# A fused macaron block on eight cores: first job in halves, heads regrouped over the last four runs, new instruction order

## The chip, the cores and the metric
The kernel runs on the 8 cores of one Trainium2 chip. All cores run the same program on different rows, nothing is exchanged between them, and the time is the device time of the slowest core, in microseconds (us). Each core has five engines with queues of their own: TensorE (PE, matmul; its weight loads are PEld), VectorE (DVE), ScalarE (ACT), GpSimd (POOL) and SyncE (SP, which issues all DMAs here). They meet only at semaphores.

## The reference
The input is one sequence of 2048 tokens of 128 channels:

```python
x = x + 0.5 * ffn(layernorm(x))     # token-shift FFN: sigmoid(xr Wr) * (relu(xk Wk)^2 Wv)
x = x + attn(layernorm(x))          # 16 heads of 64, causal softmax over all 2048 tokens, then @ w_o
x = x + 0.5 * ffn(layernorm(x))

# attention
a = einsum('nhtd,nhsd->nhts', q, k) / 8;  a = where(t < s, -inf, a);  a = softmax(a, axis=3)
y = einsum('nhts,nhsd->nthd', a, v);  return y.reshape(...) @ w_o
# ffn
x_prev = x shifted by one token;  xr = mu_r*x + (1-mu_r)*x_prev;  xk = mu_k*x + (1-mu_k)*x_prev
```

## The kernel before, in words
**Tiling.** The 2048 tokens are 16 blocks of 128 (`NB`). Every core computes the first FFN and the keys and values for all tokens, but the queries only of 16 tokens (`OWN`) in each block: 256 query tokens a core. A block's queries are a "run"; a run with its 16 heads has 256 columns. Each core also needs the token before each of its runs (for the shift of the second FFN); these 16 extra tokens times 16 heads are 256 further columns.

**The first stage** goes in four jobs of four blocks (job 0 to 3). A job is: statistics of the layer norm on DVE (`stats.a`, lines 845 and 850), the power -1/2 on POOL (`rstd.a`, lines 1041 and 1045), scaling (`scale.a`, line 866, on ACT for jobs 2 and 3), transposes on PE (`T1`, line 537), an eviction on ACT (`xT`, line 708), then matmuls `K` (line 561), `R` (line 566) and `V` (line 573), and the update of x on DVE. Jobs 0 and 1 multiply by weights into which the mix factors have been folded on ACT (`wmix`). Job 0's slab comes in two DMAs of two blocks each, but its statistics, its power and its scaling are taken for all four blocks at once. Then a second layer norm, a transpose (`T2`) and the folded query projections `Q` (line 607).

**Attention** works in groups of query columns, at most 512 (one PSUM bank) wide. A pass over the keys (`piece`, line 619, read by DVE at line 938) finds each column's greatest score; `neg` and `row` carry it, negated, into row 0 of the queries by way of PE, ACT and one DMA of SP (line 487). Then for every block of 128 keys there is a *unit*: three `scores` matmuls (lines 643 to 645), perhaps a mask on DVE (`edge`, line 957), two exponentials on ACT (lines 793 and 794), the low part of the split probabilities on DVE and POOL (`low_p`, lines 964 and 1090), and three `av` matmuls (lines 654, 655, 658). A unit's width is the number of query columns that still see that block.

Before the change the nine groups are: six of two runs each with all heads (runs 0 to 11); the *joined* group (the 256 extra columns, and heads 0 to 7 of runs 14 and 15); runs 12 and 13 with all heads; and last, runs 14 and 15 with heads 8 to 15.

**The end.** `oproj` (line 688) multiplies the sums of each head by the folded output weights in six uses of two or three heads; DVE takes the reciprocals (line 993) and adds each head, scaled, to one of two accumulators (lines 1007 and 1010), which are added at line 1013. The earlier half of the tokens goes another way (`early`, line 668). The second FFN runs as jobs 4 and 5 of 128 tokens; job 5 needs the whole sum.

**The order.** Each engine's program is a written list of step names (`PROGRAMS`); an engine does its list strictly in order, and semaphore waits hold it at a step. `warm` steps are matmuls whose result nothing reads; `WARM` says how many each step has.

## Time and profile before

| | us |
|---|---|
| median of 3 runs | 190.94 (190.76 to 191.24) |
| the profiled execution, its own time | 190.92 |
| its span, first to last instruction (core 1, the slowest) | 189.1 |
| spans of the eight cores | 188.0 to 189.1 |
| PE busy | 179.7 (95%), 1041 matmuls |
| DVE busy | 148.6 (79%) |
| ACT busy | 119.0 (63%) |
| POOL busy | 88.0 (47%) |

The table is read against the rows further down: a share over the whole span is a mean over stages, and the stages differ. The granted TensorE clock was 0.997 to 1.000 on all cores, so it needs no correction. In the timeline a matmul's duration includes its passage through the array; what a matmul costs the engine is the distance from its start to the next one's start. An fp32 matmul counts as two records (x6 for three matmuls).

### The profile page before, as it was taken

The numbers are of one execution on the slowest core, as the hardware profiler recorded it, in microseconds if no ns is written. First come the engines' busy times: TensorE is split into PE (matmuls) and PEld (weight loads), VectorE is DVE, ScalarE is ACT, GpSimd is POOL, SyncE is SP. The second block draws the span as 40 slices with busy tenths as digits, with TensorE's granted clock in tenths as the row PEclk, the third lists the DMA queues.
The fourth block names the chain that finished last, engine by engine and source line by source line (L and its number), as shares of the span: only waits on it lengthen the run. The fifth ranks groups of instructions, "written<-read, shape, count | busy, mean of one in ns | idle before, by whom it ended". The sixth has DMA issues, their size and how long they took to land.

```text
span 189.1 us, 3852 instructions; the slowest of 8 cores (188.0 to 189.1 us)
## 1 busy us (share of the span) xinstructions
PE 179.7 (95%) x1041; PEld 148.1 (78%) x1041; DVE 148.6 (79%) x437; ACT 119.0 (63%) x294; POOL 88.0 (47%) x135
## 2 busy tenths in 40 slices
PE   7879999998999999999999999999999999999973
PEld 2348878786689888788878888889998888999843
DVE  1496698999989979899999999888787566761862
ACT  3317876655486965868676747585778596864222
POOL 2569351710552966425473434244447455652310
PEclk9999999999999999999999999999999999999999
DMA  5990000000000000000002000051000003200000
GB/s 73 303 324 9 5 0 0 7 0 0 0 5 8 0 0 3 0 7 4 3 0 55 0 0 9 4 84 29 5 0 1 0 3 61 30 5 0 2 0 28
DMA packets 3391, 5.06 MB, mean 27 GB/s; under 512 B 1150, under 2 KB 2220, under 8 KB 3116
## 3 DMA queue, kind: packets, MB, share of 16 engines
q1 hardware_dynamic: 3372, 4.83, 10.4%
q8 instruction: 9, 0.15, 0.3%
q14 instruction: 10, 0.08, 0.2%
HBM read 4.53 MB, written 0.14 MB: 25 GB/s over the span
## 4 chain that ended last, share of the span: by engine, by line
PE 82%; DVE 5%; issue 4%; DMA 2%; ACT 2%; POOL 2%; POOLq 0%; SPq 0%; DVEq 0%; ACTq 0%
PE ps L658 9%; PE ps L619 9%; PE ps L643 9%; PE ps L644 9%; PE ps L645 9%; PE ps L654 9%; PE ps L655 9%; PE ps L607 5%; PE ps L566 3%; PE ps L561 3%; DMA xk<-x_slab 2%; PE ps L573 2%; PE ps L668 2%; PE ps L529 1%; DVE xn L866 1%
## 5 line engine op out<-in xcount | busy, mean ns | idle before, releaser
L1090 POOL TENSOR_TENSOR p_parts<-prob,p_parts 128x192 fp32r<-128x192 f32 (+9 forms) x88 | 60.1, 687 | 72.0 <-ACT p_parts L794 71.4
L793 ACT ACTIVATE prob<-ps 128x512 f32<-128x512 f32 (+8 forms) x88 | 46.6, 530 | 30.7 <-PE ps L645 11.8
L938 DVE TENSOR_REDUCE most<-ps 128x1 f32<-128x512 f32 (+3 forms) x86 | 51.6, 611 | 6.1 <-PE ps L619 4.4
L794 ACT ACTIVATE p_parts<-ps 128x512 fp32r<-128x512 f32 (+8 forms) x88 | 46.8, 531 | 0.0
L964 DVE TENSOR_TENSOR p_parts<-prob,p_parts 128x320 fp32r<-128x320 f32 (+8 forms) x76 | 35.7, 489 | 8.1 <-ACT p_parts L794 8.0
L654 PE MATMUL ps<-p_parts,vh 128*128 128x512 f32 (+8 forms) x88 | 31.9, 362 | 0.0
L643 PE MATMUL ps<-qh,xh 128*128 128x512 f32 (+8 forms) x88 | 31.8, 361 | 0.0
L658 PE MATMUL ps<-p_parts,vh 128*128 128x512 f32 (+8 forms) x88 | 31.4, 357 | 0.2 <-POOL p_parts L1090 0.2
L655 PE MATMUL ps<-p_parts,vl 128*128 128x512 f32 (+8 forms) x88 | 31.4, 356 | 0.0
L644 PE MATMUL ps<-qh,xl 128*128 128x512 f32 (+8 forms) x88 | 31.2, 354 | 0.0
L645 PE MATMUL ps<-ql,xh 128*128 128x512 f32 (+8 forms) x88 | 31.1, 354 | 0.0
L658 PEld LDWEIGHTS ps<-p_parts,vh 128*128 128x128 f32 x88 | 16.5, 188 | 3.2 <-POOL p_parts L1090 0.8
L619 PE MATMUL ps<-xh,qh 128*128 128x512 f32 (+3 forms) x52 | 18.6, 367 | 0.0
L643 PEld LDWEIGHTS ps<-qh,xh 128*128 128x128 f32 x88 | 16.6, 188 | 2.5
L655 PEld LDWEIGHTS ps<-p_parts,vl 128*128 128x128 f32 x88 | 16.6, 188 | 2.3
L644 PEld LDWEIGHTS ps<-qh,xl 128*128 128x128 f32 x88 | 16.6, 189 | 2.3
L645 PEld LDWEIGHTS ps<-ql,xh 128*128 128x128 f32 x88 | 16.6, 188 | 2.3
L654 PEld LDWEIGHTS ps<-p_parts,vh 128*128 128x128 f32 x88 | 16.6, 188 | 2.1
L957 DVE TENSOR_TENSOR ps<-ps,mask_k 128x16 f32<-128x16 f32 (+3 forms) x33 | 9.4, 294 | 6.5 <-PE ps L645 6.1
L619 PE MATMUL ps<-xhp,qh 128*128 128x512 f32 (+3 forms) x34 | 13.5, 402 | 0.9 <-issue 0.7
L529 PE MATMUL ps<-warm_in 128*128 128x512 bf16 x42 | 11.8, 429 | 1.3 <-POOL warm_in L1017 1.3
L607 PE MATMUL ps<-xq,fq 128*128 128x68 f32 (+1 forms) x96 | 12.5, 275 | 0.2 <-issue 0.2
(125 smaller groups left out, 249.0 us busy)
## 6 DMA issues: line engine op xcount, KB each, us to landing
wqk<-w_qk SPq DMA_DIRECT2D x1, 1024.0 KB, 8.1
wvo<-w_vo SPq DMA_DIRECT2D x1, 1024.0 KB, 10.2
wqd<-lines SPq DMA_DIRECT2D x4, 256.0 KB, 3.9
xk<-x_slab SPq DMA_DIRECT2D x3, 256.0 KB, 4.8
xk<-x_slab SPq DMA_DIRECT2D x2, 128.0 KB, 3.5
xo<-xk SPq DMA_DIRECT2D x16, 8.0 KB
wf<-w_ffn SPq DMA_DIRECT2D x1, 192.0 KB, 4.4
wqd<-lines SPq DMA_DIRECT2D x1, 128.0 KB, 4.0
```

The source lines that it names most:

```text
L619: pe.matmul(bank[:, 0:keys], qh[:, at_columns(m, tile * TB, (tile + 1) * TB)], x, start=True, stop=True).then_inc(s_mx, 1)
L643: pe.matmul(bank[:, off:end], xh[:, keys], qh[:, at], start=True, stop=False)
L644: pe.matmul(bank[:, off:end], xl[:, keys], qh[:, at], start=False, stop=False)
L645: pe.matmul(bank[:, off:end], xh[:, keys], ql[:, at], start=False, stop=True).then_inc(s_sc, 1)
L654: pe.matmul(to, vh[:, j, :], ph[:, n % NP, off:end], start=n == FIRST[m], stop=False)
L655: pe.matmul(to, vl[:, j, :], ph[:, n % NP, off:end], start=False, stop=False)
L658: pe.matmul(to, vh[:, j, :], pl[:, n % NP, off:end], start=False, stop=n == LAST[m])\
L793: act.activation(prob[:, n % NE, off:end], bank, ACT.Exp, scale=SCALE)
L794: act.activation(ph[:, n % NP, off:end], bank, ACT.Exp, scale=SCALE).then_inc(s_ex, 1)
L938: dve.tensor_reduce(most[:, m % 2, tile, part:part + 1], ps[:, mx_bank((step, n)), 0:keys], AX.X, ALU.max).then_inc(s_rd, 1)
L964: dve.tensor_tensor(pl[tile], prob[whole], ph[tile].bitcast(F32), ALU.subtract).then_inc(s_pd, 1)
L1090: pool.tensor_tensor(pl[tile], prob[whole], ph[tile].bitcast(F32), ALU.subtract).then_inc(s_pp, 1)
```

## The change
Four things are changed.

1. *First job in halves.* Statistics, power, scaling, transposes and eviction of job 0 are done for two blocks, then for the other two (`first`, `power`, `whiten`, and a branch in `T1` and `xT`). POOL now builds the masks ahead of the first power instead of behind it. `wmix` is two steps, and `K` needs only the first of them. `WARM` has 30 matmuls in place of 42: 18 in place of 25 ahead of the first transposes, 4 in place of 7 ahead of the first `K`.
2. *Groups.* The joined group holds heads 8 to 11 of runs 12 to 15 (64 columns a run); the next group holds heads 0 to 7 of runs 12 to 15, and the last heads 12 to 15 of runs 12 to 15. The number of columns over all units stays 36,992. There are 90 units (88 before), 36 of them with a mask step (32 before), 86 pieces as before with 38,144 key columns (37,888 before).
3. *Masks and copies.* Tiles of the last and the joined group mix two runs, so two further masks of 144 columns are made at the second `masks` step. The copies of the query projection for the last four runs come in 25 parts instead of 21.
4. *Output heads.* `OP_HEADS` is 3, 3, 3, 3, 2, 2 in place of 3, 3, 2, 2, 3, 3, and only the last four heads wait for the last group (the last eight before).

```diff
-WARM = [13, 2, 3, 4, 3, 3, 4, 3, 2, 2, 3]
+WARM = [12, 2, 2, 2, 2, 2, 2, 2, 2, 2]
-GROUPS += [JOINED, (NB - 4, NB - 2, 0, H), (NB - 2, NB, HH, H)]
+HL = 3 * H // 4
+LAST_GROUP = (NB - 4, NB, HL, H)
+GROUPS += [JOINED, (NB - 4, NB, 0, HH), LAST_GROUP]
-OP_HEADS = [range(0, 3), range(3, 6), range(6, 8), range(8, 10), range(10, 13), range(13, 16)]
+OP_HEADS = [range(0, 3), range(3, 6), range(6, 9), range(9, 12), range(12, 14), range(14, 16)]
-        warm warm warm warm warm T1 warm warm K R T1 V K R G T1 V T1 warm T2 G Q K R Q V T2 Q K piece
+        warm warm warm warm T1 warm warm K R T1 V K R V T1 G T1 T2 G Q K R Q V T2 Q K piece piece Q
...
@@ pe, step T1
+                    if n == 0:
+                        pe.wait_ge(s_xn0, 1)
+                        for i in range(2):
+                            mm = pe.transpose(bank[:, i * TB:i * TB + TB], xn[:, 0, i, :], ident[:, :])
+                        mm.then_inc(s_t10, 1)
+                        bank = take(FIRST_BANK, s_xT, 1)
                     pe.wait_ge(*scaled("a", n))
@@ act, step xT
+                    if n == 0:
+                        act.wait_ge(s_t10, 1)
+                        act.activation(xkT[:, 1:1 + 2 * TB], ps[:, ffn_bank("T1", 0), 0:2 * TB], ACT.Copy)
+                        act.wait_ge(s_t1, 1)
+                        act.activation(xkT[:, 1 + 2 * TB:1 + 4 * TB], ps[:, FIRST_BANK, 2 * TB:4 * TB], ACT.Copy)\
+                            .then_inc(s_xT, 1)
@@ dve
+                elif step == "first":
+                    dve.wait_ge(d_half[n], 16)
+                    for i in (2 * n, 2 * n + 1):
+                        mm = dve.bn_stats(bn[:, 0, 0, i, :], xk[:, i, :])
+                    mm.then_inc(*((s_bn["a"], 1) if n else (s_bn0, 1)))
+                    dve.wait_ge(s_bn["a"] if n else s_bn0, 1)
+                    for i in (2 * n, 2 * n + 1):
+                        mm = dve.bn_aggr(mv[:, 0, 0, i, :], bn[:, 0, 0, i, :])
+                    mm.then_inc(*((s_mv["a"], 1) if n else (s_mv0, 1)))
+                elif step == "whiten":
+                    dve.wait_ge(s_rs["a"] if n else s_rs0, 1)
+                    for i in (2 * n, 2 * n + 1):
+                        mm = dve.tensor_scalar(xn[:, 0, i, :], xk[:, i, :], mv[:, 0, 0, i, 0:1], rs[:, 0, 0, i:i + 1],
+                                               ALU.subtract, ALU.mult)
+                    mm.then_inc(*((s_xn["a"], 1) if n else (s_xn0, 1)))
@@ dve, second masks step
+                        dve.tensor_scalar(later[:, 0:1], tab[:, 3:4], TB * HH // 2, TB, ALU.is_ge, ALU.mult)
+                        dve.tensor_scalar(later[:, 1:2], tab[:, 3:4], TB * HH // 2, TB, ALU.is_lt, ALU.mult)\
+                            .then_inc(s_later, 1)
+                        dve.wait_ge(s_later, 1)
+                        dve.tensor_scalar(later[:, :], later[:, :], tab[:, 2:3], None, ALU.add).then_inc(s_later, 1)
+                        dve.wait_ge(s_later, 2)
+                        for order in range(2):
+                            dve.tensor_scalar(mask_2[:, order, :], count[:, 0:TB + OWN], later[:, order:order + 1], FAR,
+                                              ALU.is_gt, ALU.mult)
@@ pool
+                if step == "power":
+                    half = slice(2 * n, 2 * n + 2)
+                    pool.wait_ge(s_mv["a"] if n else s_mv0, 1)
+                    pool.tensor_scalar(ve[:, 0, 0, half], mv[:, 0, 0, half, 1], EPS, None, ALU.add)\
+                        .then_inc(*((s_ve["a"], 1) if n else (s_ve0, 1)))
+                    pool.wait_ge(s_ve["a"] if n else s_ve0, 1)
+                    pool.tensor_tensor(rs[:, 0, 0, half], ve[:, 0, 0, half], minus_half[:, half], ALU.pow)\
+                        .then_inc(*((s_rs["a"], 1) if n else (s_rs0, 1)))
```

The order at the start of DVE's list, before (BN_STATS and BN_AGGR are the statistics of job 0, xn its scaling; then the statistics of jobs 1 and 2):

```order
L845 BN_STATS bn<-xk 128x6 x4
L850 BN_AGGR mv<-bn 128x2 x4
L866 TENSOR_SCALAR xn<-xk,mv,rs 128x128 x4
L845 BN_STATS bn<-xk 128x6 x4
L850 BN_AGGR mv<-bn 128x2 x4
```

And after, the same place:

```order
L908 BN_STATS bn<-xk 128x6 x2
L912 BN_AGGR mv<-bn 128x2 x2
L908 BN_STATS bn<-xk 128x6 x2
L912 BN_AGGR mv<-bn 128x2 x2
L918 TENSOR_SCALAR xn<-xk,mv,rs 128x128 x4
L880 BN_STATS bn<-xk 128x6 x4
```

Job 0's statistics are now aggregated two blocks at a time; both halves' statistics stand ahead of the scaling of either half.

The middle of DVE's list after the change, between the eighth use of `Q` and the end of the fourth group's maxima (ql is the low part of the queries, later, wqk and xm are the mask steps, most a reduction of a piece):

```order
L985 TENSOR_TENSOR ql<-ps,qh 128x3x4x16
L985 TENSOR_TENSOR ql<-ps,qh 128x48 x4
L985 TENSOR_TENSOR ql<-ps,qh 128x3x8
L1001 TENSOR_REDUCE most<-ps 128x1
L963 TENSOR_SCALAR later<-tab 128x1
L964 TENSOR_SCALAR later<-tab 128x1
L967 TENSOR_SCALAR later<-later,tab 128x2
L970 TENSOR_SCALAR wqk<-zo,later 128x144 x2
L972 TENSOR_SCALAR xm<-zo,tab 128x1024
L998 TENSOR_TENSOR ps<-ps,mask_q 128x16
L1001 TENSOR_REDUCE most<-ps 128x1 x2
```

And before, around the same mask step, which stood later, in the next group:

```order
L957 TENSOR_TENSOR ps<-ps,mask_k 128x256
L938 TENSOR_REDUCE most<-ps 128x1 x2
L935 TENSOR_TENSOR ps<-ps,mask_q 128x16
L938 TENSOR_REDUCE most<-ps 128x1
L911 TENSOR_SCALAR xm<-zo,tab 128x1024
L938 TENSOR_REDUCE most<-ps 128x1 x2
L964 TENSOR_TENSOR p_parts<-prob,p_parts 128x320
```

The mask step grew by five instructions and moved ahead of the fourth group's `neg`. Of the copies of `Q`, the one with heads 8 to 10 (the first three rows of the fence after the change) has three parts more than before, and the next one, with heads 11 to 13, four more.

The end of PE's list before, from the last `av` unit on (fo,zo is `oproj`, two records a head, here as instructions; xn, xd and kact are the second FFN):

```order
L654 MATMUL ps<-p_parts,vh 128x128
L655 MATMUL ps<-p_parts,vl 128x128
L658 MATMUL ps<-p_parts,vh 128x128
L688 MATMUL ps<-fo,zo 128x129 x8
L537 MATMUL ps<-ident,xn 128x128
L537 MATMUL ps<-ident,xn 128x16
L561 MATMUL ps<-xd,wmix 128x128 x2
L529 MATMUL ps<-warm_in 128x512 x2
```

And after:

```order
L683 MATMUL ps<-p_parts,vh 128x64
L684 MATMUL ps<-p_parts,vl 128x64
L687 MATMUL ps<-p_parts,vh 128x64
L717 MATMUL ps<-fo,zo 128x129 x4
L550 MATMUL ps<-warm_in 128x512 x4
L566 MATMUL ps<-ident,xn 128x128
L566 MATMUL ps<-ident,xn 128x16
L590 MATMUL ps<-xd,wmix 128x128 x2
```

Eight heads stood behind the last unit, now four do, and three more (9 to 11) stand just ahead of the last four `av` units.

## Rows read from the trace of the kernel before

**Rows 1.** The page's slices of the span in tenths, PE and DVE.
```profile
PE   7879999998999999999999999999999999999973
DVE  1496698999989979899999999888787566761862
```

**Rows 2.** Stretches: us, each engine's busy time (instructions), granted clock, DMA share, GB/s.
```profile
28.00:40.00 12.00, 11.55 (x88) 9.83 (x87) 11.15 (x40) 7.42 (x18) 5.72 (x7) 1.00 0.01 3
...
50.00:60.00 10.00, 9.97 (x62) 8.67 (x60) 8.88 (x31) 7.19 (x24) 4.53 (x4) 1.00 0.03 6
...
80.00:110.00 30.00, 30.00 (x138) 24.54 (x137) 28.47 (x57) 21.01 (x44) 14.71 (x21) 1.00 0.05 11
...
177.30:189.10 11.80, 7.22 (x45) 5.28 (x44) 6.19 (x28) 3.07 (x13) 1.61 (x3) 1.00 0.04 11
```

**Rows 3.** Timeline of the start: start us, us, engine, line, operation, idle before.
```profile
3.15 0.48 DVE L845 BATCH_NORM_STATS2 bn<-xk 128x6 f32<-128x128 f32 x2 [3.15 <-DMA xk<-x_slab]
5.91 0.48 DVE L845 BATCH_NORM_STATS2 bn<-xk 128x6 f32<-128x128 f32 x2 [2.27 <-DMA xk<-x_slab]
7.21 1.04 POOL L1045 TENSOR_TENSOR rs<-ve,minus_half 128x4 f32<-128x4 f32 x1
8.28 1.98 DVE L866 TENSOR_SCALAR xn<-xk,mv,rs 128x128 f32<-128x128 f32 x4 [1.48 <-POOL rs L1045]
10.40 0.63 PE L537 MATMUL ps<-ident,xn 128*128 128x128 f32 x4 [1.79 <-DVE xn L866]
10.87 1.67 PE L529 MATMUL ps<-warm_in 128*128 128x512 bf16 x7
12.38 1.88 PE L561 MATMUL ps<-xkT,wmix 128*128 128x512 f32 x4
12.91 1.11 DVE L866 TENSOR_SCALAR xn<-xk,mv,rs 128x128 f32<-128x128 f32 x4 [0.29 <-POOL rs L1045]
```

**Rows 4.** Timeline between the first K and the first piece, ACT and PE.
```profile
21.53 1.64 ACT L701 ACTIVATE xn<-xk,nmr,rs 128x128 f32<-128x128 f32 x4
23.55 1.07 ACT L766 ACTIVATE fq<-ps 128x512 f32<-128x512 f32 x2
26.78 1.53 PE L607 MATMUL ps<-xq,fq 128*128 128x68 f32 x12 [0.25 <-issue]
34.99 0.53 PE L619 MATMUL ps<-xhp,qh 128*128 128x128 f32 x2 [0.45 <-issue]
```

**Rows 5.** DVE's groups by shape: xcount, busy us, mean ns, idle before.
```profile
L911 DVE TENSOR_SCALAR xm<-zo,tab 128x1024 f32<-128x1024 f32 x1 | 1.3, 1303 | 0.0
L924 DVE TENSOR_TENSOR ql<-ps,qh 128x24 fp32r<-128x24 f32 x6 | 1.1, 189 | 0.0
```

**Rows 6.** PE's timeline: first matmul of a 256- and a 128-column unit, and what follows.
```profile
173.59 0.28 PE L654 MATMUL ps<-p_parts,vh 128*128 128x256 f32 x1
...
173.94 0.22 PE L643 MATMUL ps<-qh,xh 128*128 128x128 f32 x1
...
174.22 1.20 PE L668 MATMUL ps<-zq,fo 128*128 128x144 f32 x8
```

**Rows 7.** PE's timeline: three heads of oproj, and what follows.
```profile
164.10 0.83 PE L688 MATMUL ps<-fo,zo 128*128 128x129 f32 x6
164.69 0.36 PE L643 MATMUL ps<-qh,xh 128*128 128x256 f32 x1
```

**Rows 8.** Timeline of the end, on ACT, PE and DVE.
```profile
177.40 0.22 ACT L820 ACTIVATE zo<-ps 128x64 f32<-128x64 f32 x1 [1.01 <-PE ps L658]
177.72 2.02 PE L688 MATMUL ps<-fo,zo 128*128 128x129 f32 x16 [0.36 <-issue]
178.45 0.17 DVE L993 RECIPROCAL rz<-ps 128x2 f32<-128x2 f32 x1 [0.33 <-PE ps L688]
181.54 0.29 DVE L1013 TENSOR_TENSOR xo<-xo,odd 128x128 f32<-128x128 f32 x1
183.73 0.30 PE L537 MATMUL ps<-ident,xn 128*128 128x128 f32 x1 [0.20 <-DVE xn L866]
```

More of the change, by code:

```diff
@@ L205 @@
     "sp": """
-        row row own sums row line row sums own row spread row own sums sums line spread line spread row
-        sums line row spread line own spread out out
+        own row sums row own row own sums line spread sums row sums line spread row row line row sums
+        line own spread line row spread spread out out
     """,
@@ L929, in _ @@
                     if edge < k0 + keys:
-                        dve.wait_ge(s_mask, 2 if ahead(m, tile) else 1)
+                        kind = mask_kind(m, tile)
+                        dve.wait_ge(s_mask, 1 if kind == "own" else 2)
                         start = max(edge, k0)
-                        mask = (mask_e if ahead(m, tile) else mask_q)[:, start - edge:k0 + keys - edge]
+                        mask = {"own": mask_q, "ahead": mask_e, "early first": mask_2[:, 0, :],
+                                "late first": mask_2[:, 1, :]}[kind][:, start - edge:k0 + keys - edge]
                         own = ps[:, mx_bank((step, n)), start - k0:keys]
```

187 lines of the change are left out of this document (104 added, 83 removed).

## The prediction
> **What bounds the kernel now.** I read the slices of the span first [rows 1]. PE stands at 9 from the third slice to the last but two, and DVE is at 9 or just under it in the first half. The table of stretches says the same in numbers [rows 2]: from 50 us on PE is busy to within 0.03 us, and in 80 to 110 us DVE is busy 28.47 of 30. So PE sets the pace, with DVE close behind; what the change adds to PE there lasts, and what it adds to DVE is free only while DVE's small slack holds. Two places are set by latency. At the start PE stands 1.79 us for the scaling of job 0 [rows 3], and at the end (177.3 to 189.1 us) nobody is busy for long: 7.22 us of 11.8 on PE [rows 2]. The change works on both ends and pays in the middle.
>
> The profiled execution took 190.92 us, 1.8 more than its span of 189.1, and lies 0.02 under the median of the runs (190.94). The sum below is made against 190.92.
>
> **The start.** The first half of job 0's slab is read at 3.15 us and the second at 5.91 [rows 3]; the DMA order is not changed. Before, DVE took 0.48 for the second half's statistics and then aggregated four blocks, POOL's power ran from 7.21 to 8.25, the scaling from 8.28 to 10.26 (0.5 a block, beside POOL's mask work), and PE transposed from 10.40; seven warm matmuls followed, 1.51 us from 10.87 to 12.38, so K started at 12.38 [rows 3].
>
> Now the masks are made before the first power, during the wait for the DMA, where POOL has nothing to do. DVE aggregates the second half by about 6.65. The first half is scaled from there (its power is done by about 5.2) in about 0.55, at 0.28 a block, which is what job 1's scaling cost without the mask work beside it (1.11 for four [rows 3]). The second half's power I put at 0.7 for two columns (1.04 for four [rows 3]): 7.0 to 7.75. Its scaling ends at 8.35, the transposes run at 8.4, the four warm matmuls at 1.51/7 = 0.216 each end at 9.55, and the eviction of 256 columns ends before that. K starts at 9.6 in place of 12.4: 2.8 us earlier. If the power of two columns costs as much as four, 2.45 earlier.
>
> Not all of it lasts. PE's list from K to the third transpose has no waits to lose, but job 3's scaling on ACT (1.64 us from 21.53 [rows 4]) now follows the eviction of job 2: third transpose ends at 19.6, eviction 0.5, scaling 1.64, so job 3's transposes start at 21.8. ACT copies two tiles of 512 columns in 1.07 us [rows 4]; it now evicts G (1.07), the transposes of job 3 (one tile, 0.5) and T2 (two tiles and a small part, 1.2), 2.75 us in all behind the scaling's end at 21.75, and the first Q starts at 24.4 to 24.5; before, at 26.78 [rows 4]: 2.4 gained at best. From there to the first piece both lists hold the same work; ACT has one copy of values (0.6) more in front of the Q it waits for, of which I let 0.2 show. First piece at 32.8 in place of 34.99 [rows 4]: **2.2 us gained**.
>
> **The queue of DVE behind it.** From 28 us DVE is nearly full: 11.15 of 12 us, then 8.88 of the ten from 50 [rows 2]. The mask step was 1.30 us [rows 5]; it gains two masks of 144 columns (0.3 each) and three tiny operations (0.15 each), 1.05 in all, and stands now in the same stretch as the last uses of Q, which have seven extra small parts less three saved ones, 4 x 0.189 [rows 5] = 0.75. That is 1.8 us more where DVE had 1.12 us of idle time before. PE waits for DVE at pieces (two banks) and at Q (two banks). I charge **0.5**; the ends are 0 (all in the slack) and 1.8 (none).
>
> **Work on PE.** Columns are equal, but widths differ. A 256-column matmul costs (173.94 - 173.59)/3 = 0.117 us, a 128-column one (174.22 - 173.94)/3 = 0.093 [rows 6]: half the columns save a fifth. No row shows 64 or 80 columns; the bounds are 0.093 (a floor) and 0.047 to 0.058 (in proportion), and I take the nearest row, 0.093. A unit has six matmuls. Joined group: 304, 288, 144 become 240, 160, 80: -0.061 x 6 = -0.4. The next group gains units of 384 (0.176, in proportion to 256) and 128: 0.269 x 6 = +1.6. The last: two of 256 become 192 and 64: -0.036 x 6 = -0.2. Sum **+1.0** (+0.5 at the lower bound). Pieces: 256 more key columns, **+0.1**. Output heads: three heads cost 164.69 - 164.10 = 0.59 [rows 7], 0.197 each. Twelve instead of eight now stand in the full part: 4 x 0.197 = **+0.8**.
>
> The Trainium skill has a rule on this in "TensorE: Matmul & The Clock Gate", "Wait — 56ns, not 53.3ns?": start to start is the columns over the clock plus about 2.5 ns, with a floor near 25 ns. By it a 128-column matmul would cost 56 ns and a 64-column one 29, and the sum would be under the lower bound. The trace disagrees here (93 ns at 128 columns), so I stay with the rows.
>
> **The end.** Before: the last unit ends at 177.3; the copy of the sums starts at 177.40; PE does eight heads from 177.72; DVE starts at 178.45 and is then busy with eight accumulations, two reciprocals and the scaling of job 4 until the two accumulators are added at 181.54 to 181.83; job 5's transpose is at 183.73 [rows 8]. From the last unit's end to that sum is 4.5 us. Now heads 9 to 11 are accumulated while the last units run. From the unit's end: copy (128 columns) 0.3, PE, first reciprocal at +1.2; the scaling of job 4 (0.6) falls into that wait; two heads (0.55), reciprocal, two heads (0.55), sum done at +3.05. **-1.45 us**. What is late next: job 4's transposes are held by four warm matmuls, so K and R of job 4 end at about +4.4, and job 5's transpose is due at +4.9 (1.9 after the sum, as before). It fits by 0.5 us. Two more DVE masks stand before the last units, and the last unit's low part queues on DVE behind job 4's statistics; that is inside the rounding while PE has four units left to do.
>
> **Sum.** -2.2 + 0.5 + 1.0 + 0.1 + 0.8 - 1.45 = -1.25. 190.92 - 1.25 = **189.7 us**. With terms between their bounds this case covers 188.9 to 190.6.
>
> **Rivals.**
> *All of the start survives.* The order is written anew for these lists, and PE lost nothing behind DVE before, though DVE was 95% busy [rows 2]. Then 2.75, not 1.7, is kept, and small units cost +0.5: -2.75 + 0.5 + 0.1 + 0.8 - 1.5 = -2.85, **188.1 us**. Against it: the chain over ACT worked out above.
>
> *DVE becomes the bound.* One mechanism: between the first piece and the end of the joined group DVE gets the masks (1.05), the Q parts (0.75), the joined group's extra mask parts (0.4) and the next group's four edges for two (0.3 there, as they are half as wide), with their waits about 2.9 us, against 1.53 us of idle time in 80 to 110 [rows 2]. It decides as soon as PE reaches pieces before DVE has freed a bank, from about 50 us on. If nothing is absorbed, that stretch ends 2.9 - 2.2 = 0.7 later than before, the work behind it adds 1.6 - 0.2 + 0.8 = 2.2, the end gives 1.45: +1.45, **192.4 us**. Against it: PE waited nowhere in that stretch before, with DVE as full.
>
> *The clock.* Ahead of the first transposes stand 18 warm matmuls in place of 25; they end near 6.9 us, and up to 9.6 PE does little. The granted clock stays at full (2.4 GHz) in every stretch read [rows 2], and the warm matmuls after an idle 1.79 us still ran at 0.216 us for 512 columns [rows 3], the full-speed pace. If it falls to 1.2 GHz here, a climb costs what twice the pace costs over some 3 us of work, about 1.6 us: -1.25 + 1.6 = +0.35, **191.3 us**.
>
> The page "TensorE: Matmul & The Clock Gate", "What's actually happening", of the Trainium skill says that the chip halves the clock after an idle window and gives it back after a busy one. The idle spans here are no longer than the one in [rows 3] that left the pace whole, so I give it little.
>
> **How the numbers follow.** Forecast 0.56; all of the start survives 0.20; DVE the bound 0.13; the clock 0.06; anything else, near no change, 0.05. A measurement here can tell about 0.3%, 190.4 to 191.5. Of the forecast's case 0.84 lies below that, with the second case 0.67 faster; same 0.09 + half of the clock's case + the rest and a sliver of DVE's, 0.16; slower 0.17. The range reaches from just under the second case to short of the third: 188.0 to 191.9; the likeliest case's own is 188.9 to 190.6.
>
> **What would show it.** K's first matmul near 9.6 us and the first piece near 32.8. PE's timeline from 50 us on: no idle time where the forecast holds, gaps before pieces and Q between 54 and 66 us, released by DVE, where DVE is the bound. The end of the last unit near 177.5. Matmuls of 64 columns at 0.09 apart. From the last unit's end to the sum of the accumulators 3.05 us, to job 5's transpose 4.9. Wrong would be: the last unit ending past 178.5, a granted clock under 1 before 30 us, or a tail in which the gap from the last unit to the sum stays over 4 us.

## The result, and the profile after

The changed kernel took 194.64 us in the median of four runs (193.36 to 195.51), against 191.06 for the kernel before on the same chip: a ratio of 1.0177, 95% interval 1.0144 to 1.0211. It is slower, by 1.4 to 2.1%; the forecast was 189.7 us with a range of 188.0 to 191.9, and the time lies outside it. The profiled execution took 193.36 us with a span of 191.6. In some executions of any of these kernels, the kernel before among them, two or more cores of one half of the chip show a granted clock of 0.82 to 0.86 and the time is 207 to 213 us: these are left out of all times, counts and ratios below, and the ratios leave out besides every run more than 1.5% above its kernel's fastest, so that they can hide a fall.

The cores do not agree with one another any more, and that is the first thing to read. Of the changed kernel, each core's span and its mean granted TensorE clock:

```profile
core 3: 188.1 us, clock 1.000
core 4: 189.1 us, clock 0.996
core 5: 191.6 us, clock 0.982
core 6: 187.9 us, clock 1.000
```

Seven cores end at 187.1 to 189.1 us, one at 191.6, and that one had a clock of 0.982. In the four runs one or two cores each showed this (6 of 32 core-executions with a clock under 0.985, in the median 192.6 us), and the others' median is 188.15. The eight cores of the kernel before have a median of 188.3 and a slowest of 189.1. The sum promised 189.1 - 1.25 = 187.85 for the slowest core; the slowest core that did not fall stood at 188.5 to 189.4 in the four runs. So even without a fall the gain was not there, and the time is set by the core that fell.

Where it fell is in the page's slices (of 4.8 us each), PE and its granted clock:

```profile
PE   7999599999899999999999999999999999999974
...
PEclk9999957999999999999999999999999999999999
```

In the fifth slice PE is at 5, in the sixth the clock is at 5, in the seventh at 7, and from there on at 9. [Rows 1] show PE at 9 in the fifth slice before. Two timelines of PE over the same place, first core 5, then core 0, where the clock stayed whole (L566 the transposes of jobs 2 and 3, L626 G, L610 the second transposes, L636 Q, L590 K):

```profile
19.35 1.16 PE L626 MATMUL ps<-wkd,wqd 64*128 64x128 f32 x16
22.52 0.63 PE L566 MATMUL ps<-ident,xn 128*128 128x128 f32 x4 [2.02 <-ACT xn L730]
...
25.57 2.83 PE L636 MATMUL ps<-xq,fq 128*128 128x68 f32 x12
28.19 2.02 PE L590 MATMUL ps<-xm,wf 128*128 128x512 f32 x2
```

```profile
21.92 0.63 PE L566 MATMUL ps<-ident,xn 128*128 128x128 f32 x4 [1.22 <-ACT xn L730]
...
23.27 1.16 PE L626 MATMUL ps<-wkd,wqd 64*128 64x128 f32 x16 [0.29 <-ACT xkT L744]
24.41 1.53 PE L636 MATMUL ps<-xq,fq 128*128 128x68 f32 x12
25.77 1.07 PE L590 MATMUL ps<-xm,wf 128*128 128x512 f32 x2
```

Every core stands idle ahead of job 3's transposes: 1.22 us on seven, 2.02 on core 5. Behind it the same matmuls take 2.83 in place of 1.53 us and 2.02 in place of 1.07. In stretches (us, PE's busy time and count, granted clock), core 5 and then core 0:

```profile
20.00:24.00 4.00, 1.89 (x20) 1.00 0.03 7
24.00:32.00 8.00, 8.00 (x44) 0.57 0.00 0
32.00:40.00 8.00, 7.53 (x56) 1.00 0.01 2
```

```profile
22.00:30.00 8.00, 7.71 (x68) 1.00 0.01 2
```

44 matmuls in eight busy microseconds, where core 0 did 68. The granted clock of 0.57 is a mean over 2.4 GHz at first and 1.2 GHz from about 24.5 to 31.5 us. The first piece ran at 36.47 us on core 5 and at 32.63 on core 0, and this difference of 3.8 us is still there at the end (191.6 and 187.7). Of it 0.6 us is there at job 3's transposes (22.52 and 21.92), from the longer wait; the fallen clock made the way from there to the first piece 13.95 us long in place of 10.71, which is 3.2 us. By their mean clocks two of the six fallen cores spent some 7 us at 1.2 GHz ((1 - 0.982) x 191.6 x 2 = 6.9) and four some 10 us (clocks of 0.972 to 0.974).

Why core 5 stood 0.8 us longer is read from the chain of waits, where `DMA wqk<-w_qk` has 5% of the span, and from POOL, DVE and ACT on that core:

```profile
15.01 1.89 POOL L1136 TENSOR_TENSOR wqd<-wqk 128x1024 f32<-128x1024 f32 x1 [2.02 <-DMA wqk<-w_qk]
16.86 2.34 POOL L1136 TENSOR_TENSOR wkd<-wqk 128x1024 f32<-128x1024 f32 x1
...
20.54 0.16 DVE L924 SCALAR_TENSOR_TENSOR nmr<-mv,rs 128x4 f32<-128x4 f32 x1 [1.76 <-POOL rs L1117]
...
20.73 1.65 ACT L730 ACTIVATE xn<-xk,nmr,rs 128x128 f32<-128x128 f32 x4 [0.74 <-DVE nmr L924]
```

The load of wqk (1 MB) landed 10.5 us after its issue; on the other cores 7.8 to 9.5, and 7.4 to 11.0 before. POOL's two differences wait for it, job 3's power stands behind them, and job 3's scaling behind that. On the other seven cores the scaling waits only for ACT's own queue, as the change has put it behind job 2's eviction: that is the 1.22 us.

### The profile page after: what moved, and what is told of

Same layout as the page of the kernel before. It is cut to its first block, busy times and chain, and to the rows that moved or that the text cites. A ratio compares the mean times of both kernels' runs of the same rounds, so it can differ in the third digit from the quotient of the medians.

```text
span 191.6 us, 3899 instructions; the slowest of 8 cores (187.1 to 191.6 us)
## 1 busy us (share of the span) xinstructions
PE 182.6 (95%) x1041; PEld 150.8 (79%) x1041; DVE 149.7 (78%) x455; ACT 121.2 (63%) x305; POOL 89.3 (47%) x139
## 4 chain that ended last, share of the span: by engine, by line
PE 78%; DMA 5%; POOL 4%; issue 4%; DVE 3%; ACT 2%; SPq 2%; POOLq 0%; ACTq 0%
PE ps L648 9%; PE ps L672 9%; PE ps L673 9%; PE ps L674 9%; PE ps L687 9%; PE ps L683 9%; PE ps L684 9%; PE ps L636 6%; DMA wqk<-w_qk 5%; PE ps L697 2%; PE ps L590 2%; PE ps L602 1%; POOL wkd L1136 1%; POOL rs L1117 1%; PE ps L717 1%
## 5 line engine op out<-in xcount | busy, mean ns | idle before, releaser
L1162 POOL TENSOR_TENSOR p_parts<-prob,p_parts 128x192 fp32r<-128x192 f32 (+10 forms) x90 | 59.5, 665 | 72.9 <-ACT p_parts L831 72.5
L830 ACT ACTIVATE prob<-ps 128x512 f32<-128x512 f32 (+9 forms) x90 | 46.9, 521 | 31.1 <-PE ps L674 10.0
L831 ACT ACTIVATE p_parts<-ps 128x512 fp32r<-128x512 f32 (+9 forms) x90 | 46.8, 520 | 0.0
L1027 DVE TENSOR_TENSOR p_parts<-prob,p_parts 128x320 fp32r<-128x320 f32 (+9 forms) x78 | 35.6, 465 | 7.8 <-ACT p_parts L831 7.6
L683 PE MATMUL ps<-p_parts,vh 128*128 128x512 f32 (+9 forms) x90 | 32.6, 363 | 0.0
L672 PE MATMUL ps<-qh,xh 128*128 128x512 f32 (+9 forms) x90 | 32.4, 360 | 0.0
L684 PE MATMUL ps<-p_parts,vl 128*128 128x512 f32 (+9 forms) x90 | 31.9, 354 | 0.0
L687 PE MATMUL ps<-p_parts,vh 128*128 128x512 f32 (+9 forms) x90 | 31.7, 352 | 0.1
L673 PE MATMUL ps<-qh,xl 128*128 128x512 f32 (+9 forms) x90 | 31.7, 353 | 0.0
L674 PE MATMUL ps<-ql,xh 128*128 128x512 f32 (+9 forms) x90 | 31.7, 352 | 0.0
L636 PE MATMUL ps<-xq,fq 128*128 128x68 f32 (+1 forms) x96 | 14.0, 294 | 0.0
L636 PEld LDWEIGHTS ps<-xq,fq 128*128 128x128 f32 x96 | 13.3, 208 | 0.7 <-issue 0.2
## 6 DMA issues: line engine op xcount, KB each, us to landing
wqk<-w_qk SPq DMA_DIRECT2D x1, 1024.0 KB, 10.5
```

Source lines behind the costliest of these rows:

```text
L636: mm = pe.matmul(bank[:, i * width:(i + 1) * width], fq[:, h, :], xq[:, b0:b1, :].rearrange("c r p -> c (r p)"), start=True, stop=True)
L672: pe.matmul(bank[:, off:end], xh[:, keys], qh[:, at], start=True, stop=False)
L673: pe.matmul(bank[:, off:end], xl[:, keys], qh[:, at], start=False, stop=False)
L674: pe.matmul(bank[:, off:end], xh[:, keys], ql[:, at], start=False, stop=True).then_inc(s_sc, 1)
L683: pe.matmul(to, vh[:, j, :], ph[:, n % NP, off:end], start=n == FIRST[m], stop=False)
L684: pe.matmul(to, vl[:, j, :], ph[:, n % NP, off:end], start=False, stop=False)
```

## The experiments

All spans and times are compared with the kernel before, run beside them (191.0 to 191.1 us in each set). "Fallen" is a core with a mean clock under 0.985 (about 6 us or more at 1.2 GHz), "short" one from 0.985 to 0.996. Of the kernel before no core fell in 928 core-executions, and seven are short. The changed kernel itself was run only in its own four executions, not beside the experiments, so a difference between its 6 of 32 and the count of a variant also holds whatever differs between chips.

| run | median us | ratio to before, 95% | fallen | short |
|---|---|---|---|---|
| the change | 194.64 | 1.0177 (1.0144 to 1.0211) | 6 of 32 | 0 |
| e1_fill | 190.95 | 0.9993 (0.9968 to 1.0017) | 0 of 96 | 4 |
| e2_scale_early | 196.94 | 1.0286 (1.0246 to 1.0327) | 32 of 48 | 10 |
| e3_before_gap | 192.00 | 1.0049 (1.0029 to 1.0069) | 0 of 80 | 0 |
| e4_warm25 | 191.26 | 0.9986 (0.9956 to 1.0015) | 2 of 80 | 0 |
| e5_both_fills | 191.03 | 0.9994 (0.9979 to 1.0009) | 0 of 88 | 0 |
| e6_scale_right | 196.58 | 1.0280 (1.0247 to 1.0314) | 20 of 40 | 5 |
| e7_before_long_gap | 194.42 | 1.0198 (1.0164 to 1.0232) | 1 of 32 | 18 |
| e8_old_start | 193.54 | 1.0132 (1.0111 to 1.0153) | 2 of 40 | 14 |
| e9_wvo_later | 191.16 | 0.9997 (0.9973 to 1.0021) | 1 of 80 | 10 |
| e10_fill_wvo_later | 190.36 | 0.9972 (0.9956 to 0.9988) | 0 of 96 | 1 |
| e11_new_start_only | 191.34 | 1.0014 (0.9991 to 1.0037) | 0 of 64 | 1 |
| e12_new_start_wvo_later | 190.50 | 0.9976 (0.9951 to 1.0000) | 0 of 96 | 1 |
| e13_neg_first | 190.91 | 0.9989 (0.9968 to 1.0011) | 0 of 96 | 20 |
| e14_before_wvo_later | 190.89 | 1.0009 (0.9974 to 1.0045) | 0 of 96 | 4 |
| e15_neg_update_first | 190.34 | 0.9968 (0.9957 to 0.9979) | 0 of 96 | 0 |

**The idle, or the warm matmuls that were taken away?** Theory A: the fall comes from the idle ahead of job 3's transposes. Theory B: it comes from the shorter warm-up. The first expectation names a third, C: the chip lowers some core's clock whatever is run. Four kernels are set against them.

e1_fill puts a warm step of five matmuls into the idle of the changed kernel.

```diff
-        warm warm warm warm T1 warm warm K R T1 V K R V T1 G T1 T2 G Q
+        warm warm warm warm T1 warm warm K R T1 V K R V T1 G warm T1 T2 G Q
```

> The changed kernel with one warm step of five matmuls (about 1.08 us) put between G and job 3's transposes, where PE stood idle 1.22 us on seven cores and 2.02 us on core 5. Theory A (that idle stretch, in a part of the list with no warm matmuls, lets the clock fall on some cores): no core falls below a mean clock of 0.99 outside the last ten us, and the slowest core takes what undisturbed cores took, 187.1 to 189.1 us of span, so 189.5 to 190.5 us, ratio to before 0.993 to 0.998. Theory B (the fall comes from the fewer warm matmuls ahead of job 0, or from any total of activity in the first 10 us): cores fall as before, 193 to 195 us. Theory C (the chip lowers the clock of some core whatever is run, as a disturbance): 193 to 195 us too.

No core of 96 fell, against 6 of 32, and the time is the kernel's before (the 189.5 to 190.5 us expected with it did not come). The filled place on core 0:

```profile
20.77 1.25 PE L550 MATMUL ps<-warm_in 128*128 128x512 bf16 x5
22.05 0.63 PE L566 MATMUL ps<-ident,xn 128*128 128x128 f32 x4
```

The transposes start when they did: 2.9 us behind those of job 2, as on core 0 of the change (22.05 - 19.15 and 21.92 - 19.00). In the profiled run core 2 fell for a short time at another idle, ahead of job 1's transposes (slab 1 landed late), with a clock of 0.57 from 14 to 18 us:

```profile
13.90 0.72 PE L566 MATMUL ps<-ident,xn 128*128 128x128 f32 x4 [1.99 <-DVE xn L901]
14.42 1.92 PE L602 MATMUL ps<-wf,kact 128*128 128x128 f32 x8
```

e2_scale_early was to remove the idle by doing job 3's scaling earlier on ACT (the edit shown), and with it its `shift` on DVE and its power on POOL.

```diff
-        wmix xT wmix relu xT tanh scale relu tanh xT scale G xT T2
+        wmix xT wmix relu xT tanh scale relu tanh scale xT G xT T2
```

> The changed kernel with job 3's power on POOL ahead of the two subtractions that wait for the 1 MB weight load, the bias of the scaling on DVE ahead of job 0's update, and job 3's scaling on ACT ahead of the eviction of job 2, as it stood in the kernel before. No warm matmul is added. Theory A: the idle stretch ahead of job 3's transposes goes from 1.22 to 2.02 us down to under 0.5, no core falls, and the first piece comes up to 0.8 us earlier: 189.0 to 190.3 us. Theories B and C: cores fall as in the changed kernel, 193 to 195 us. If A holds, whether it beats the filled gap tells what the idle stretch cost by itself, beside the clock.

The expectation missed: the edit made a larger idle two steps further on, and two thirds of the cores fell. DVE's shift stood in front of job 0's update and held it, and beside POOL's differences the shift took 1.85 us and the update's sum 1.75, where they take 0.16 and 0.69. The kernel did worse than the change, but as a longer idle it speaks for A. It ran on the same chip beside e1_fill, where no core is in the column "fallen", and that is against C. Core 0:

```profile
21.30 0.66 PE L566 MATMUL ps<-ident,xn 128*128 128x128 f32 x4
25.36 1.08 PE L610 MATMUL ps<-ident,xv 128*128 128x128 f32 x4 [3.41 <-issue]
```

e3_before_gap makes the change's idle in the kernel before, where all 25 warm matmuls are kept, by swapping one `scale` and one `xT` in ACT's list.

> The kernel before with one exchange on ACT: the eviction of job 2 ahead of the scaling of job 3, as the changed kernel has it. Theory A: job 3's transposes come 0.6 to 0.9 us later, PE idles there about 0.6 to 1.2 us, and if such a stretch alone is enough the clock falls on a core in some executions (192 to 195 us); if it has to be longer or stand where less warm work precedes, the time is 191.0 to 192.0 us with the clock whole. Theory B and C: no fall more than in the kernel before, 191 to 192 us.

An idle of 1.42 us on all eight cores of the profiled run, no fall in 80 core-executions, 0.9 us more. e4_warm25 gives the changed kernel its 25 warm matmuls back (`WARM = [12, 9, ...]`) and leaves the order.

> The changed kernel with 25 warm matmuls ahead of the first transposes in place of 18, as before. Theory A: the gap ahead of job 3's transposes is untouched or only shifted, and cores fall as in the changed kernel: 193 to 196 us. Theory B: no core falls, 190.5 to 191.5 us (the first transposes some 0.8 us later, as the warm matmuls end later).

The idle stayed (1.22 us on seven cores, 1.50 on one), and 2 cores of 80 fell. Fewer cores fell than in the change, as B says, but some still did. It need not be the warm-up as such: K starts 1.2 us later on the median core, and a late wqk is then less late against it. That this is why falls became rare is argued and not shown; e9_wvo_later below bears on it.

**A longer idle in the old kernel.** e7_before_long_gap moves the scaling behind G's eviction as well.

```diff
-        wmix xT relu xT tanh scale relu tanh scale xT G xT T2
+        wmix xT relu xT tanh scale relu tanh xT G scale xT T2
```

> The kernel before, with its 25 warm matmuls and its old start, and ScalarE's scaling of job 3 put behind job 2's eviction and behind job 0's gate eviction: idle ahead of job 3's transposes of about 2.5 us, where one place less gave 1.4 us and no fall in 80 core-executions. Theory A: the clock falls on most cores, to half for some 8 us, and the slowest core is at 193 to 195, 4 us above the kernel before and not 1.1 us more than the shorter gap. Theory B (the warm matmuls protect): no fall, 193.1 (192.0 and the 1.1 us of more idle).

The idle is 2.38 us on every core, and in the profiled run four cores of eight lost the clock at it, with 25 warm matmuls and the old start. Core 0 kept it, core 4 did not (24 to 30 us: busy, count, clock):

```profile
25.37 0.63 PE L537 MATMUL ps<-ident,xn 128*128 128x128 f32 x4 [2.38 <-ACT xn L701]
...
24.00:30.00 6.00, 4.33 (x39) 1.00 0.00 0
```

```profile
24.54 0.63 PE L537 MATMUL ps<-ident,xn 128*128 128x128 f32 x4 [2.38 <-ACT xn L701]
...
24.00:30.00 6.00, 5.46 (x37) 0.72 0.00 0
```

That is against B: warm matmuls ahead of the first transposes don't protect. It also corrects A: the same idle lowers the clock on some cores and not on others, and the falls were shorter than expected (some 3 us, where the change's were 7 to 10), which is why 18 of 32 are in the column "short". Core 5 fell twice. Its first fall followed an idle of 2.04 us ahead of job 0's transposes, the very place of the 1.79 us in [rows 3]; the second line is the same core from 10 to 16 us (granted clock 0.72):

```profile
10.33 0.63 PE L537 MATMUL ps<-ident,xn 128*128 128x128 f32 x4 [2.04 <-DVE xn L866]
...
10.00:16.00 6.00, 5.67 (x18) 2.88 (x19) 5.61 (x31) 0.69 (x2) 4.51 (x7) 0.72 0.65 227
```

**Both idles filled.** e5_both_fills adds four warm matmuls ahead of job 1's transposes to e1_fill.

> The changed kernel with two warm steps added: four matmuls ahead of job 1's transposes (idle of 0.5 to 2.0 us there when slab 1 lands late) and five ahead of job 3's (idle of 1.2 to 2.0 us). Theory A (a fall of the clock comes from an idle stretch of TensorE of about 2 us in the start, anywhere in it): no core falls, the short fall of the run with only the second fill (clock 0.991, span 190.1) is gone too, and the slowest core is near 188.9, the time near 190.7. Theory B (the falls come from the 9 warm matmuls fewer ahead of the first transposes): falls as in a kernel with 16, about one core in five. If the warm matmuls only push real work back where the slab is early, the time is that of the kernel before, 191.1 to 191.3.

No core fell, not even for a short time; the time stayed at 191.03. With both idles filled the clock stays whole, and the gain of the start is still not there. That is the second question.

**Scaling early, better placed.** e6_scale_right leaves job 0's update first on DVE and puts job 3's power between the two differences on POOL.

> The changed kernel with job 3's scaling made earlier instead of its gap filled: GpSimd's power for job 3 between its two differences of wqk, VectorE's small nmr behind job 0's update (not ahead of it, which held the update back in the earlier attempt), ScalarE's scaling ahead of job 2's eviction. Theory A: the idle ahead of job 3's transposes shrinks from 1.2 to 2.0 us to under 0.5 us, no core falls from it, and since no warm matmul is in the way the time is 190.2 to 190.8, below the filled one. Rival: the gap ahead of job 1's transposes, at the late slab, is as bad on some cores, and one core in twenty falls there. Theory B (fewer warm matmuls are the cause): one core in five falls, 194 us.

Missed again: 20 of 40 cores fell, on the chip where e5_both_fills had none. On core 6, where wqk landed 8.2 us after its issue (11.5 on core 1), the idle ahead of job 3's transposes is 0.27 us and the span 187.6. On the others G, the transposes of job 3 or the second transposes came late, and one idle followed another. DVE's nmr, 0.16 us elsewhere, beside POOL's difference of wqk on core 0:

```profile
17.94 1.89 POOL L1136 TENSOR_TENSOR wkd<-wqk 128x1024 f32<-128x1024 f32 x1
...
18.00 1.85 DVE L924 SCALAR_TENSOR_TENSOR nmr<-mv,rs 128x4 f32<-128x4 f32 x1 [0.16 <-POOL rs L1117]
...
24.57 1.09 PE L610 MATMUL ps<-ident,xv 128*128 128x128 f32 x4 [1.84 <-issue]
```

Four values a partition took as long as POOL's 1024 columns, and everything on DVE behind them was 1.7 us later.

**What the rest of the change costs.** e8_old_start is the changed kernel with the old start put back on all four engines.

> The changed kernel with the start of the kernel before put back (first job whole, 25 warm matmuls, the old order of the start on all four engines); regrouped ends, joined group, output projection and tail as in the change. Theory A (all falls come from the start, the rest costs what the sum said): no fall; +1.0 small units, +0.1 pieces, +0.8 four heads, -1.45 tail, up to +0.5 VectorE: 191.6 to 192.1 against 191.1, a ratio of 1.002 to 1.005. Rival (the start's gain was small, and the tail's gain is what carried the whole-clock cores): 190.6 or less, ratio under 0.998.

It came out 1.4 us above the bound that I gave, and the trace shows an idle that neither parent has: 1.30 us ahead of the first piece, for DVE's low part of the keys. Three of eight cores lost the clock behind it; core 0 (no fall) and core 6, each with its stretch of 34 to 42 us:

```profile
35.73 0.53 PE L639 MATMUL ps<-xhp,qh 128*128 128x128 f32 x2 [1.30 <-DVE xl L965]
...
34.00:42.00 8.00, 6.58 (x49) 1.00 0.02 4
```

```profile
34.45 0.56 PE L639 MATMUL ps<-xhp,qh 128*128 128x128 f32 x2 [1.30 <-DVE xl L965]
...
34.00:42.00 8.00, 7.55 (x36) 0.57 0.01 4
```

Its middle can still be read. From the first piece to job 4's transposes the median core took 145.0 us before and 147.1 in the change; here three of the five cores with a whole clock took 147.1 and two 148.1 and 148.4. From there to the end it was 9.0, 8.0 and 8.0. Regrouping and its end cost at least 1.1 us whatever the start. On some cores they cost more: in the nine profiles of kernels with the new groups ten of 72 cores have a middle that is 0.5 to 1.4 us longer than the 147.1 of most, while the 32 cores of before, e3_before_gap, e7_before_long_gap and e14_before_wvo_later lie within 0.2 us. The largest case holds one wait of PE for ACT that the cores at 147.1 don't have (e10_fill_wvo_later, core 4):

```profile
97.02 0.47 PE L673 MATMUL ps<-qh,xh 128*128 128x512 f32 x1 [1.12 <-ACT p_parts L832]
```

The sum had no such term. What delays that wait on one core and not on another is open.

**The late landing.** e9_wvo_later holds the load of wvo, the last 1 MB, until wqk has landed.

```diff
+            sp.wait_ge(d_qk, 16)
             sp.dma_start(wvo[:, :, :, :], w_vo).then_inc(d_vo, 16)
```

> The changed kernel with the load of wvo (1 MB) held until wqk has landed; nothing else. Theory D (what lengthens the idle ahead of job 3's transposes from 1.2 to 2.0 us on one core in five is wqk landing late, because 2 MB a core on eight cores are asked for at once): wqk lands 1 to 2 us sooner on the late cores, the idle is 1.2 us on every core, at most one core in thirty falls, 190.0 to 190.8. Rival E (wqk's landing doesn't depend on wvo, which is served behind it): landings of 7.8 to 10.5 us from issue as now, one core in five or six falls, 194 us.

One core of 80 fell and ten more for a short time, against 6 of 32; the time, 191.16 us, is above the range expected. In the profiled run wqk landed after 7.2 to 9.6 us and the idle was 1.22 us on all eight cores. That fits the late wqk as what made 1.2 into 2.0 us, but the profile of the change had 1.22 us on seven cores as well. All profiles together say more: wqk's latest landing on any core was 9.6 to 10.5 us from its issue in the six kernels with the hold, and 10.5 to 12.0 in the eleven without. So the hold takes off the late end. The ten short falls were not in the profiled run, and where they came from is open. e10_fill_wvo_later has the fill too.

> The changed kernel with five warm matmuls ahead of job 3's transposes and wvo held until wqk has landed. Theory D: no fall, wqk sooner on the late cores, slowest core 188.2 to 188.6 in place of 189.1, time 190.0 to 190.5. Rival E: as with the fill alone, 190.95.

190.36 us, and the interval is below 1. e14_before_wvo_later is the control, the kernel before with the hold alone.

> The kernel before with wvo held until wqk has landed, nothing else. It tells whether the 0.6 us that the hold gave behind the fill belongs to the new start alone. If late landings of wqk cost the old start nothing on most cores (it idled at the difference of wqk on one core of eight, 0.78 us): 190.9 to 191.1, no change. If the slowest core is always one with a late load, in either kernel: 190.3 to 190.6, and the new start itself is worth little.

No difference that can be told. The interval is wide, though: four of the twelve runs took 192.5 to 192.9 us, with one short fall each, and 0.9974 is inside it. So the control does not rule out that the hold by itself gives most of what e10_fill_wvo_later gains.

**The start alone.** e11_new_start_only is the kernel before with the changed start and the fill; e12_new_start_wvo_later has the hold as well.

> The kernel before with the changed start alone (first job in halves, 16 warm matmuls, the start's new order on four engines) and the five warm matmuls ahead of job 3's transposes; groups, output projection, tail and the order behind the start as before. By the medians of eight cores the changed start brings the first piece 1.6 us forward, and from the first piece on the changed kernel is 1.1 us longer (145.0 to 147.1 us up to job 4's transposes, 9.0 to 8.0 behind them). If the parts add up: 189.4 to 189.9, ratio 0.991 to 0.994. Rival (the order behind the start was made for the old start, and VectorE's small parts come late as with the reverse mixture, 1.3 us at the first piece): 190.6 to 191.3.

> The kernel before with the changed start alone, the five warm matmuls and wvo held until wqk has landed. Theory D and parts that add up: 188.9 to 189.5, the fastest so far. Rival E: as without the hold.

First pieces at 32.7 to 32.8 us in the median, as forecast for the start, and yet 191.34 and 190.50, for e11_new_start_only its rival's range and for e12_new_start_wvo_later 1 us above what was expected. Both have an idle of 1.1 us at about 39 us on every core (e12_new_start_wvo_later, core 1):

```profile
37.02 1.23 PE L620 MATMUL ps<-xq,fq 128*128 128x68 f32 x10
39.34 0.60 PE L640 MATMUL ps<-ident,neg 128*1 128x128 f32 x4 [1.09 <-DVE neg L983]
...
36.41 2.72 DVE L885 TENSOR_SCALAR xv<-xk,mv,rs 128x127 f32<-128x127 f32 x4
...
36.64 1.90 POOL L1109 TENSOR_TENSOR wvo<-wvo,col_v 128x1024 f32<-128x1024 f32 x1
```

The scaling of xv takes 1.11 us alone (the same step at 20.69 and 27.20 us), and 2.72 beside POOL's fold of wvo: one of its four instructions took 1.96 us in place of 0.33. e13_neg_first puts `neg` ahead of it.

```diff
-        ... piece Q piece scale.b neg update piece Q
+        ... piece Q piece neg scale.b update piece Q
```

> The kernel before with the changed start, five warm matmuls ahead of job 3's transposes, wvo held until wqk has landed, and VectorE's row of maxima (neg, 0.14 us) ahead of its scaling of xv, which took 2.72 us beside GpSimd's fold of wvo where it takes 1.11 alone; TensorE idled 1.09 us there on every core. If the old groups and tail are what makes the rest 1.1 us shorter than in the changed kernel, and the mixture's idle was all that hid it: slowest core 187.5 to 187.9, time 189.3 to 189.8, ratio 0.991 to 0.994. Rival (the idle is only moved, since the same VectorE work comes next in the chain): 190.3 to 190.6.

The rival was right about the idle: it moved to the next thing behind the scaling (1.14 to 1.18 us, released by DVE's `gated`). The time is above both ranges of the expectation. In the profiled run two of the eight cores lost the clock behind it, and 20 of the 96 cores over all runs are short; that these fell at the same idle is argued from the profiled run. e15_neg_update_first puts `update` ahead of it too.

> The mixture (kernel before, changed start, five warm matmuls, wvo held until wqk has landed) with VectorE's row of maxima and job 1's whole update (gated and its sum, 1.4 us) ahead of its scaling of xv, so that the scaling runs where GpSimd's fold of wvo is about to end. If the idle of 1.1 us at 39 us is the last thing between the start's gain and the end: first piece at 32.7, 145.1 us from there to job 4's transposes, no idle over 0.5 us behind 33 us, no fall, slowest core 187.5 to 188, time 189.3 to 189.9. Rival (VectorE and GpSimd collide at another place, since their work between 36 and 40 us adds up to more than TensorE's): an idle of about 1 us later on, 190.4 to 190.9.

190.34 us, ratio 0.9968, no core below 0.996 in 96. The time lies between the two ranges of the expectation, nearer the rival's. An idle of 0.69 us is left at 41 us. By the ratios it beats the changed kernel by 4.0 us and the one before by 0.6. Of the start's 1.6 us about one comes back as DVE's waits between 39 and 48 us (146.0 us from the first piece to job 4's transposes, where the kernel before has 145.0; 0.69 us of that is the idle).

## Why the prediction was wrong

**The step that failed is the rival of the clock.** It looked for an idle at one place, ahead of K (6.9 to 9.6 us), priced a fall at 1.6 us, and gave it 0.06. The fall came 13 us later, and with the longer wait it cost 3.8 us on the core of the profile, 3.2 of them by the clock (4.4 between the medians of fallen and whole cores). The price was too low by its length: it counted 3 us at half pace, which no row had shown, where 7 to 10 came. The sign that I had named, a granted clock under 1 before 30 us, did come on core 5. The numbers for the idle stood in my own sum: it let the third transpose end at 19.6, behind which G takes some 1.1 us, and put job 3's transposes at 21.8, since their scaling now follows job 2's eviction. That is an idle of 1.1 us (1.22 in the trace), which I used as a delay and never listed as an idle; and the two neighbours (0.29 us ahead of the second G, up to 1.0 for a late slab) were not listed either. The bound that I leaned on, an idle of 1.79 us that had left the pace whole [rows 3], was one core of one execution. e7_before_long_gap (2.38 us, four of eight cores), e8_old_start (1.30 us, three of eight) and e13_neg_first (1.14 to 1.18 us, two of eight) show that the same idle decides differently from core to core: a single case without a fall bounds nothing. e1_fill and e5_both_fills show the other side: with the idle filled, no core fell.

**The time of the slowest of eight cores** was the second miss behind it. An event that hits one core in five sets the time in most executions: here in four of four. The sum followed one core.

The page "TensorE: Matmul & The Clock Gate", "What's actually happening", of the Trainium skill says that the windows in which the chip looks at the activity run freely and don't start with the kernel. By that rule equal idles can end differently on different cores, and the trace agrees: 2.38 us on eight cores of e7_before_long_gap, four falls. I had drawn on the same section for a small chance, where it spoke for a chance on each core at each idle.

**The start, -2.2.** The later positions came out: K at 8.5 to 9.4 us (9.6 forecast), job 3's transposes at 21.3 to 22.3 (21.8), the first Q at 24.41 on core 0 (24.4), the first piece at 32.63 (32.8). The power of two columns took 0.72 us (0.7). In between luck had a part: on core 0 K came 1.1 us early, and 0.88 us of it was lost ahead of job 1's transposes, in a stretch that the sum said had no waits to lose. What was too large is the base: I subtracted from core 1's 34.99 [rows 4], the slowest, which had the idle of 1.79 us ahead of its first transposes [rows 3]. The median core before had its first piece at 34.27, and the gain there is 1.6 us. After the change there are late cores as well, now by slab 1 and wqk (core 2 of e1_fill, core 5 of the change).

**DVE's queue, +0.5.** PE's wait for DVE's maxima is 0.5 us in the change (0.3 before), so the term was 0.2; from 50 us to the last unit PE has no idle on core 0 of the changed kernel (its busy time, then that of PEld, DVE, ACT and POOL):

```profile
80.00:110.00 30.00, 30.00 (x137) 24.45 (x137) 28.38 (x59) 20.56 (x42) 14.46 (x21) 1.00 0.03 10
```

The rival of DVE as the bound is wrong: DVE is as full as in [rows 2] and PE does not wait for it there.

**Small units, pieces, heads: +1.0, +0.1, +0.8.** From the first piece to the last matmul of the last unit it was 142.1 us before (core 1) and 144.6 after (core 0): +2.5, where these and DVE's term sum to +2.4. A 64-column matmul is new to the rows:

```profile
175.05 0.20 PE L672 MATMUL ps<-qh,xh 128*128 128x64 f32 x1
...
175.30 0.92 PE L717 MATMUL ps<-fo,zo 128*128 128x129 f32 x6
```

Three take 0.25 us, 0.083 each: the floor that I took (0.093, [rows 6]) was near, and the value in proportion (0.047) far off. By the rule of the Trainium skill that I had set beside it ("TensorE: Matmul & The Clock Gate", "Wait — 56ns, not 53.3ns?") it would be 29 ns. This trace disagrees too, where every matmul has a weight load of its own (0.19 us each in the page of the profile). The two timelines also split the +2.5, if every group of matmuls is charged with the distance to the next one's start: the units cost 1.2 us more (1.0 forecast), the heads of `oproj` 0.9 (0.8) and the pieces 0.9 (0.1); the rest, with fewer warm matmuls among it, gives 0.5 back. The pieces' 0.9 may hold short waits that the timeline does not mark as idle. So the term mis-sized here is the pieces; with DVE's 0.2 they cost 1.1 us, where the sum had 0.6 for both.

**The end, -1.45.** On core 1 before, the last matmul of the last unit and job 4's transposes; the rest of that end is in [rows 8]:

```profile
177.09 0.28 PE L658 MATMUL ps<-p_parts,vh 128*128 128x128 f32 x1
...
180.02 0.46 PE L537 MATMUL ps<-ident,xn 128*128 128x128 f32 x2 [0.27 <-DVE xn L866]
```

On core 0 after, the last matmul, DVE's sum of the two accumulators, and job 5's transpose:

```profile
177.23 0.28 PE L687 MATMUL ps<-p_parts,vh 128*128 128x64 f32 x1
...
180.21 0.29 DVE L1076 TENSOR_TENSOR xo<-xo,odd 128x128 f32<-128x128 f32 x1
...
182.39 0.30 PE L566 MATMUL ps<-ident,xn 128*128 128x128 f32 x1 [0.62 <-DVE xn L901]
```

From the unit's end (177.45, which is 0.22 behind the last matmul's start, as the 177.3 of the prediction was) the sum is done at +3.05, as forecast, against 4.5 before, and job 5's transpose stands at +4.94 (4.9). Counted from the last matmul's start both come 1.5 us sooner than before. About 0.4 us of that lie between the unit's end and job 4's transposes and the rest behind them.

**All together,** the middle and the end give +1.1 in place of +0.95, the start -1.6 in place of -2.2, and a core with a whole clock -0.3 to -0.5. That alone would have been no change within what can be told, and e1_fill and e5_both_fills, with no core fallen, measured 0.9993 and 0.9994. The fallen clock made it slower.

What stays open: why a fall lasts 7 to 10 us in the changed kernel and in e6_scale_right, 3 to 10 in e2_scale_early, 3 and 7 in e8_old_start, and 3 to 4 in e7_before_long_gap and e13_neg_first; and what beside its length decides whether an idle lowers the clock. The later load of wvo behind the fill (0.9972 against 0.9993) helps by less than the intervals can tell apart for sure.

## What to carry to other kernels

When a sum puts a step of TensorE later than the end of the step ahead of it, write that difference down as an idle, with the place, and ask what it would cost at half the clock; a few warm matmuls there cost nothing on a core where nothing else is late (e1_fill: the transposes did not move) and bought 3.5 us (ratios of 1.0177 and 0.9993). Judge the risk on all cores of several executions, because with eight cores an event that hits one core in five sets the time in most runs. A new start on an old order loses its gain at the next collision of VectorE and GpSimd, so trace the first 20 us behind the edit and not just the edit.

## What the hardware showed that I had not expected

- An idle of TensorE in the first 41 us was followed by a fallen clock at 1.18 us (2 cores of the 8 with 1.14 to 1.18, e13_neg_first), 1.30 us (3 of 8, e8_old_start), 1.67 us (e2_scale_early), 1.99 (e1_fill), 2.02 us (the change), 2.04 us (e7_before_long_gap) and 2.38 us (4 of 8, the same); 1.22 us (seven cores of the change), 1.42 us (all cores of e3_before_gap), 1.79 us [rows 3] and 1.87 us (e2_scale_early) left it whole. All six cores of e2_scale_early with an idle of 2.68 to 3.41 us fell.
- In a fall the same matmuls take about twice as long (2.83 in place of 1.53 us, 2.02 in place of 1.07): some 7 us at 1.2 GHz cost 3.2 us on the core of the profile.
- VectorE beside GpSimd: nmr (128x4) 1.85 us in place of 0.16 beside a difference of 1.89 us (e6_scale_right), the scaling of xv 2.72 in place of 1.11 beside the fold of wvo. The page "SBUF — State Buffer", "SBUF: two separate sides", of the Trainium skill says that the two engines share one pair of ports as an exclusive lock, which a VectorE operation with two SBUF inputs, or in a two-port mode, or a GpSimd one holds for the whole instruction if it starts first. The trace agrees: nmr has two inputs in SBUF, started second (18.00 and 17.94 us), and ended when the long one did (19.85 and 19.83 us).
- One load of 1 MB landed 7.0 to 12.0 us after its issue (e3_before_gap, e2_scale_early), with the same program on eight cores at once.
